# Layer-0 attention: score chunks issued one by one between halves of the transposed score chunks

### What does this kernel compute?

```python
scores = jnp.einsum('bqhd,bkhd->bhqk', q, k) / jnp.sqrt(jnp.float32(HD))
scores = jnp.where(causal[None, None], scores, jnp.float32(-1000000000.0))
probs = jax.nn.softmax(scores, axis=-1)
out = jnp.einsum('bhqk,bkhd->bqhd', probs, v).reshape(b, s, HID)
...
s = _L0_attn_ref(xn, ...)
g = _silu(_L0_ffn_ref(xn, ...))
x = x + s * g
```

### What was edited?

The loop over units steps through 11 halves of the 6 transposed chunks (the last chunk, 512 columns wide in all, is one piece) instead of the 6 chunks. After each half comes one score chunk of unit u+2, where two score chunks followed each whole transposed chunk before (one after the last). The turned maximum stays behind the second half of transposed chunk 1, and now has three score chunks ahead of it in the unit instead of two. The value blocks of unit u-1 stand behind halves 4, 6, 8 and 9 and their score chunks, where they stood behind transposed chunks 2, 3, 4 and 5 and ahead of those steps' score chunks. ScalarE's and VectorE's own order is as before.

```diff
--- before.py
+++ after.py
@@ -538,8 +538,8 @@
 
     E_CHUNKS = ((0, 0, 2), (0, 2, 2), (1, 0, 2), (1, 2, 2), (2, 0, 4), (3, 0, 4))
     N_E = len(E_CHUNKS)
-    S_AT = ((0, 1), (2, 3), (4, 5), (6, 7), (8, 9), (10,))
-    MAX_AT, PV_AT = 1, 2
+    HALVES = tuple((c, i) for c, (k, _, n) in enumerate(E_CHUNKS) for i in range(1 if n * (S - k * P) <= S else 2))
+    MAX_AT, PV_AT = 3, (4, 6, 8, 9)
     N_LOAD = 7
     with ExitStack() as ctx:
         t = Scope(nc, ctx)
@@ -626,23 +626,23 @@
                                                w["ident_b"][:, :])
                 last.then_inc(mt_ready, 1)
 
-            def turned_score(u, c):
+            def turned_score(u, c, half):
                 slot, (k, h0, n), at = u % NSLOT, E_CHUNKS[c], u * N_E + c
-                if c == 0:
+                if c == 0 and half == 0:
                     pe.wait_ge(m_placed, u + 1)
-                if at >= 2:
+                if at >= 2 and half == 0:
                     pe.wait_ge(exp_done, at - 1)
                 wide = S - k * P
-                each = S // wide
-                for lo in range(0, n, each):
-                    bank, heads = 2 * (at % 2) + lo // each, min(each, n)
-                    for h in range(heads):
-                        nc.tensor.matmul(ps[:, bank, h * wide:(h + 1) * wide], ks[slot][0:STACK + MROWS, h0 + lo + h, k * P:(k + 1) * P],
-                                         qs[slot][0:STACK + MROWS, h0 + lo + h, k * P:S], start=(h == 0), stop=False, skip_group_check=True)
-                    diagonal = ps[:, bank, 0:heads * wide].rearrange("p (h c) -> p h c", h=heads)[:, :, 0:P]
-                    last = nc.tensor.matmul(diagonal, w["ident_b"][:, :], w["mask_kq"][:, :].unsqueeze(1).broadcast_to([P, heads, P]),
-                                            start=False, stop=True, skip_group_check=True)
-                last.then_inc(st_ready, 1)
+                heads = min(S // wide, n)
+                lo, bank = half * heads, 2 * (at % 2) + half
+                for h in range(heads):
+                    nc.tensor.matmul(ps[:, bank, h * wide:(h + 1) * wide], ks[slot][0:STACK + MROWS, h0 + lo + h, k * P:(k + 1) * P],
+                                     qs[slot][0:STACK + MROWS, h0 + lo + h, k * P:S], start=(h == 0), stop=False, skip_group_check=True)
+                diagonal = ps[:, bank, 0:heads * wide].rearrange("p (h c) -> p h c", h=heads)[:, :, 0:P]
+                last = nc.tensor.matmul(diagonal, w["ident_b"][:, :], w["mask_kq"][:, :].unsqueeze(1).broadcast_to([P, heads, P]),
+                                        start=False, stop=True, skip_group_check=True)
+                if lo + heads == n:
+                    last.then_inc(st_ready, 1)
 
             def values(u, k):
 
@@ -665,15 +665,14 @@
                 if u == 0:
                     turn_max(0)
             for u in range(NU):
-                for c in range(N_E):
-                    turned_score(u, c)
-                    if c == MAX_AT and u + 1 < NU:
+                for i, (c, half) in enumerate(HALVES):
+                    turned_score(u, c, half)
+                    if i == MAX_AT and u + 1 < NU:
                         turn_max(u + 1)
-                    if u and c >= PV_AT:
-                        values(u - 1, c - PV_AT)
                     if u + 2 < NU:
-                        for i in S_AT[c]:
-                            score(u + 2, i)
+                        score(u + 2, i)
+                    if u and i in PV_AT:
+                        values(u - 1, PV_AT.index(i))
             for k in range(NBLK):
                 values(NU - 1, k)
 
@@ -704,7 +703,7 @@
                     nc.scalar.activation(pt[u % 2][:, h0:h0 + n, START[k]:START[k + 1]], src, ACT.Exp, scale=float(HD) ** -0.5).then_inc(exp_done, 1)
                     if c == 1 and u >= 2:
                         take_out(u - 2)
-                    if c == MAX_AT + 1 and u + 1 < NU:
+                    if c == 2 and u + 1 < NU:
                         copy_max(u + 1)
             take_out(NU - 2)
             take_out(NU - 1)
```

### Where does the old version spend its time?

The page is one execution under the profiler, slowest core; times in us unless marked ns, Lnnn a source line. Parts: engine busy times, 40 slices in busy tenths (PEclk is TensorE's granted clock), DMA queues, the critical chain, the costliest instruction groups (busy, mean ns, idle before and its releaser), DMA issues. The chain is left out here.

```text
span 3276.8 us, 47767 instructions
## 1 busy us (share of the span) xinstructions
PE 2696.3 (82%) x16994; PEld 1748.3 (53%) x16994; DVE 1857.3 (57%) x5243; ACT 1684.0 (51%) x3718; POOL 727.2 (22%) x732
## 2 busy tenths in 40 slices
PE   5886799999994579999999999999999999983011
PEld 2443334433433446776777777777767776763010
DVE  2321777777761245555555555555555555554997
ACT  2443577777770055555555555555555555541110
POOL 3665021122112411111111111111111111101436
PEclk9988799999997789999999999999999999996555
DMA  2444433333314530000000000000000000001013
GB/s 80 155 134 130 128 116 107 108 109 110 107 50 153 180 110 3 3 3 10 3 11 3 4 9 4 3 11 3 11 3 4 9 3 4 3 4 62 26 40 114
DMA packets 127699, 174.34 MB, mean 53 GB/s; under 512 B 19312, under 2 KB 100592, under 8 KB 127344
## 3 DMA queue, kind: packets, MB, share of 16 engines
q1 hardware_dynamic: 119280, 162.43, 16.1%
q0 software_dynamic: 8192, 8.94, 1.0%
HBM read 115.21 MB, written 56.10 MB: 52 GB/s over the span
## 5 line engine op out<-in xcount | busy, mean ns | idle before, releaser
L732 DVE CUSTOM_DVE_ANT_0 a_masked<-ps,a_behind 128x128 bf16<-128x128 f32 (+3 forms) x1024 | 446.7, 487 | 138.8 <-PE ps L618 137.3
L704 ACT ACTIVATE a_p<-ps 128x1024 f32<-128x1024 f32 (+2 forms) x384 | 337.8, 881 | 150.3 <-PE ps L643 148.6
L1407 DVE TENSOR_TENSOR m_mem<-ps,m_mem 128x516 f32<-128x516 f32 x224 | 155.8, 695 | 392.8 <-PE ps L1153 392.8
L1038 POOL TENSOR_TENSOR m_pr<-m_pr,m_prec 128x512 f32<-128x512 f32 x128 | 133.0, 1039 | 988.0 <-DVE m_prec L1379 988.0
L1290 ACT ACTIVATE m_am<-ps,m_rd 64x128 f32<-64x128 f32 x896 | 251.5, 355 | 108.3 <-DVE m_rd L1396 106.0
L1153 PEld LDWEIGHTS ps<-m_delta,m_kn 128*128 128x128 f32 x1792 | 231.6, 193 | 139.1 <-issue 92.4
L618 PE MATMUL ps<-a_k,a_q 96*128 96x128 bf16 (+3 forms) x1024 | 233.1, 309 | 83.0 <-DVE a_rowmax L732 46.5
L1153 PE MATMUL ps<-m_delta,m_kn 128*128 128x129 f32 x1792 | 246.9, 280 | 24.8 <-DVE m_delta L1402 24.8
L1080 PE MATMUL ps<-m_xT,m_wk 128*128 128x512 f32 x512 | 262.2, 595 | 0.0
L1080 PE MATMUL ps<-m_xT,m_wq 128*128 128x512 f32 x512 | 243.2, 598 | 10.1 <-issue 8.8
L598 POOL DMA_DIRECT2D outs<-a_o x256 | 127.9, 506 | 547.9 <-ACT a_o L691 528.2
(11 more groups left out here) (238 smaller groups left out, 5053.0 us busy)
## 6 DMA issues: line engine op xcount, KB each, us to landing
parts<-p_part SPq DMA_DIRECT2D x192, 128.0 KB
a_q<-parts SPq DMA_DIRECT2D x64, 192.0 KB
a_k<-parts SPq DMA_DIRECT2D x64, 192.0 KB
values<-p_v SPq DMA_DIRECT2D x16, 544.0 KB, 4.7
a_v<-values SPq DMA_DIRECT2D x64, 136.0 KB
outs<-a_o POOLq DMA_DIRECT2D x256, 34.0 KB, 2.2
a_q<-parts SPq DMA_DIRECT2D x64, 128.0 KB
a_k<-parts SPq DMA_DIRECT2D x64, 128.0 KB
```

The costliest lines, as they stand in the source:

```text
L704: nc.scalar.activation(pt[u % 2][:, h0:h0 + n, START[k]:START[k + 1]], src, ACT.Exp, scale=float(HD) ** -0.5).then_inc(exp_done, 1)
L732: last = nc.vector.tensor_tensor_reduce(masked[:, to:to + wide], ps[:, 4 + at % 2, h * wide:(h + 1) * wide], behind[:, S - wide:S], 1.0, - ...
L1407: nc.vector.tensor_tensor(mem[:, :, :], region(0, WB), mem[:, :, :], ALU.add).then_inc(mem_ready, 1)
```

### How long did it take before?

| | before |
|---|---|
| median of 3 runs | 3277.49 us |
| lowest and highest | 3273.44 and 3283.75 us |
| profiled execution, its own time | 3278.63 us |
| span of its profile | 3276.8 us |
| PE busy over the span | 2696.3 us (82%) |
| DVE, ACT busy over the span | 1857.3 us (57%), 1684.0 us (51%) |
| 600 to 750 us (layer-0 attention): PE, DVE, ACT busy | 138.80, 115.04, 115.53 us of 150 |
| granted TensorE clock in that stretch | 1.00 |

### What happened to the run time?

Run time went up by 2.8%.

The kernel became slower: 3368.54 us median (3362.2 to 3371.61, 4 runs) against 3275.81 us (3273.44 to 3283.75, 4 runs), a ratio of 1.0282 with a 95% interval of 1.0267 to 1.0296. That is 92.7 us.

A forecast was written before the change was run, and what follows sets the result against it. The prediction took TensorE's in-order queue to set the pace in layer-0 attention, at 9.95 us a unit. About 0.85 us more per unit over some 62 units made 53 us: 3330 us, range 3300 to 3352.

The forecast's parts named there:

- the sum at the end: Layer-0 attention: each unit grows by about 0.85 us, over some 62 units 53 us, giving 3330 us.
- The path by which the time is lost: Layer-0 attention: chunk 2's wait holds half of turned chunk 1, then exponential, output copy and first value product.
- The chain from chunk to value block: After a unit's last score chunk: chunk 2 at 2.88 us, exponential about 3.5, copy's end and value product about 5.1.
- The growth of the unit: Layer-0 attention: first value product at 5.1 instead of 4.29 us, the rest hardly changed, so about 0.85 us more.
- That the finer alternation does not help what ends last: Layer-0 attention: VectorE's later waits, which finer alternation shortens, are not what ends last; no size given.
- it shortens VectorE's waits: Layer-0 attention: finer alternation shortens VectorE's later waits; no size given.
- The strongest case for a faster kernel: Layer-0 attention: copy in time, TensorE's 0.74 us waiting per unit gone, 46 us, 3231 us; faster by over 0.3%: 0.07.

### Why the prediction missed

The kernel became slower as forecast, but by 93 us, where 53 us (3330 us, at most 3352) were expected. The step that failed is the sum at the end, "so the unit grows by about 0.85 us. Over some 62 units that is 53 us". TensorE's clock had no term in it, and no reason was given for that; the runs showed 26 us there. And the growth of a unit at full clock was mis-sized: it was 1.03 us, 11 us more over 62 units. The path by which the time is lost was forecast as it is.

**The main cause.** The change puts score chunk 2 (the third of 11) of a later unit into TensorE's in-order queue ahead of the second half of the second transposed chunk and the turned maximum. That score chunk can start only 2.87 us after the last score chunk of the unit ahead of it, since VectorE must first reduce that one, form the maximum's parts and reduce chunk 0. The half behind it, though ready, waits too; with it the exponential that reads it, with that the copy of an earlier unit's output that ScalarE does next, and with that the first block of the value product. With this one chunk moved into that place in the order of before, and nothing else changed, the kernel took 3350.6 us against 3277.25; with it taken back out of the change, 3300.14 against 3368.54.

**The chain from chunk to value block** has the links that were forecast, counted from the last score chunk ahead of it: chunk 2 at 2.87 us (2.88 forecast), the exponential at 3.58 (about 3.5), the end of the copy at 5.09 (about 5.1). That the last of these agrees is partly luck: 3.5 with the 0.92 and 0.59 us that the sum adds makes 5.0. The value block came at 5.24 instead of 5.1, because the matmul starts 0.15 us after the copy's end, which the sum had not counted. That the copy is the link was shown by moving only the copy, ahead of that exponential: the wait ahead of chunk 2 stayed at 1.03 us, and the kernel took 3294.61 us instead of 3368.54.

**The growth of the unit** was 1.03 us (9.95 to 10.98 at full clock), not 0.85: 64 us over 62 units, 11 us more than forecast. The later start of the value block, 5.24 instead of 4.29 us, is 0.95 us of it, where 0.81 was forecast; the other 0.08 us arise behind that block, and no run shows by what.

**The clock** was left out. It stood at 1.00 through the attention before. With the change each unit has two idle stretches of TensorE, 1.03 us ahead of chunk 2 and 0.65 us ahead of the value block, and in 15 of 59 full units the clock fell to half for over 3 us, in the second stretch or just behind it. Those units take 12.4 to 12.5 us, the others 10.97, and the mean clock fell to 0.96. With the idle stretches filled by matmuls that nobody reads, the clock was back at 1.00, all 59 units took 10.96 to 10.97 us, and the kernel took 3342.58 us, so the clock is worth 26 us. The two terms make 64 + 26 = 90 of the 93 us. The Trainium skill, "TensorE: Matmul & The Clock Gate", section "Part 1: The HAM clock gate (the "warmup" mystery)", says that the throttled clock is the default and that activity releases it; the traces agree with the second half, with 0.50 after some of the waits and 1.00 throughout where useless matmuls filled them.

**That the finer alternation does not help what ends last** held, and it costs a little: with chunk 2 put back, the rest of the change still left 23 us. That it shortens VectorE's waits, as was said besides, did not hold over a unit: VectorE's idle time ahead of the score chunks was 2.19 us a unit before (87.9 us in 40.2 units), 3.48 with the change (122.4 in 35.2) and 2.43 with chunk 2 put back (95.0 in 39.1). With chunk 2 back, score chunk 4 waits for VectorE ahead of the first value block, which starts at 4.52 instead of 4.29 us. With chunk 4 behind the block again the block started at 4.05 us, but score chunk 6 then waited about 0.21 us for VectorE to take chunk 4, and the kernel took 3295.27 us, 18 us more than before. How much of these 18 us is that wait and how much something else in the new order was not separated.

**The strongest case for a faster kernel**, the copy in time and all of TensorE's waiting gone for 3231 us, did not come about: waiting rose from 0.74 to 1.69 us a unit. Even with the copy moved early it was 1.03 us a unit, all of it ahead of chunk 2.

### What carries over to other kernels?

In an in-order queue, ask of each instruction moved forward when its own input is there, and then what ready work stands behind it and who else waits for that work, over engines, until something that ends the round. What a wait costs depends on what stands behind it: with the output copy moved away, the order with 1.03 us of waiting ahead of chunk 2 took 10.25 us a unit, no more than with chunk 2 put back, though 0.30 more than before; with the copy behind it, the same wait cost another 0.73 us a unit. Where a change adds idle time to a TensorE that runs at full clock, price the clock as well: here it was 26 of 93 us.

### What did the hardware show that was not expected?

The clock fell though TensorE was far from resting: in a unit of 10.98 us its listed idle was 1.03 and 0.65 us, and PE was busy 128.27 of 150 us. It fell in 15 of 59 such units and not in the others. With the first stretch of idle alone, 1.03 us a unit, as in the run with the output copy moved early, the clock stayed at 1.00 from 600 to 900 us. And useless matmuls made a kernel faster: 3342.58 us with them, 3368.54 without.
